# Reciprocal roots on VectorE in the closing stage, attention weights prepared during the sort

**Profile.** One profiled execution on the slowest core, in us unless ns is written; L12 is line 12 of the kernel. 1 busy time (PEld: TensorE's weight loads), 2 busy tenths in 40 slices (PEclk: granted clock), 3 DMA queues, 4 the chain that ended last, 5 costly groups with the idle time before them and its releaser, 6 DMA issues. The chain is left out here.

```text
span 3769.4 us, 43902 instructions
## 1 busy us (share of the span) xinstructions
PE 3058.5 (81%) x13746; PEld 2374.8 (63%) x13746; DVE 2554.0 (68%) x5178; ACT 1929.0 (51%) x5472; POOL 2657.5 (71%) x2356
## 2 busy tenths in 40 slices
PE   5899989898854888884899999999999999998000
PEld 4677767676643656553677777777777777776000
DVE  6698777768653656553456777777778777777367
ACT  3666666666423454552455555555555555554012
POOL 3577787778437775775777777777777777776484
PEclk9999999898956778886999999999999999999555
DMA  2000000010112211111122323332333223331733
GB/s 96 9 23 20 23 20 23 20 34 23 34 74 61 43 40 41 32 22 43 49 61 77 76 68 82 80 91 64 84 84 85 74 66 84 85 83 36 149 106 76
DMA packets 176063, 220.37 MB, mean 58 GB/s; under 512 B 112467, under 2 KB 142610, under 8 KB 167922
## 3 DMA queue, kind: packets, MB, share of 16 engines
q10 hardware_dynamic: 23184, 121.65, 9.2%
q1 hardware_dynamic: 99106, 76.64, 7.5%
q0 software_dynamic: 53568, 19.73, 5.6%
HBM read 128.40 MB, written 71.06 MB: 53 GB/s over the span
## 5 line engine op out<-in xcount | busy, mean ns | idle before, releaser
L1541 POOL DMA_INDIRECT gathered<-scratch_node_src,gather_index x1280 | 1253.7, 979 | 405.7 <-issue 389.8
L1603 PE MATMUL rows_ps<-table_plane,window_hot 128*128 128x512 f32 x6144 | 1483.9, 400 | 29.6 <-ACT quarter_rows L1708 22.2
L1603 PEld LDWEIGHTS rows_ps<-table_plane,window_hot 128*128 128x128 f32 x6144 | 1151.2, 189 | 357.2 <-issue 62.2
L389 PE MATMUL conv_out<-conv_in,w_conv 128*128 128x512 f32 x3600 | 900.8, 414 | 154.1 <-DVE conv_in L194 99.4
L389 PEld LDWEIGHTS conv_out<-conv_in,w_conv 128*128 128x128 f32 x3600 | 703.5, 196 | 350.6 <-issue 127.7
L1655 ACT ACTIVATE near_squared<-source_rows,window_rows 128x256 f32<-128x256 f32 x768 | 348.5, 502 | 457.4 <-PE rows_ps L1603 457.0
L1789 DVE TENSOR_SCALAR window_hot<-source_rows,window_rows 128x256 fp32r<-128x256 f32 x768 | 250.2, 367 | 300.8 <-PE rows_ps L1603 299.2
L1804 DVE COPY_PREDICATED rows_ps<-window_bits,rows_ps 128x512 f32<-128x512 int32 (+1 forms) x768 | 427.3, 556 | 17.9 <-PE rows_ps L1603 4.7
L226 DVE TENSOR_TENSOR keys<-keys 128x1024 f32<-128x1024 f32 x232 | 332.5, 1474 | 40.1 <-DMA keys<-keys 37.2
L1658 ACT ACTIVATE window_hot<-near_squared,one_column 128x512 fp32r<-128x512 f32 x384 | 277.6, 723 | 12.5
L480 ACT ACTIVATE relu<-relu,stat 128x128 f32<-128x128 f32 (+1 forms) x384 | 158.5, 503 | 169.8 <-POOL stat L551 169.8
(11 more groups left out here) (336 smaller groups left out, 4368.1 us busy)
## 6 DMA issues: line engine op xcount, KB each, us to landing
source_rows<-scratch_src_rows ACTq DMA_DIRECT2D x32, 1536.0 KB
scratch_edge_state<-state ACTq DMA_DIRECT2D x32, 768.0 KB
gathered<-scratch_node_src,gather_index POOLq DMA_INDIRECT x1280
scratch_expert_out<-expert_out ACTq DMA_DIRECT2D x16, 1024.0 KB, 4.0
ring<-gathered SPq DMA_DIRECT2D x32, 400.0 KB, 2.9
x_raw<-in_x_dram ACTq DMA_DIRECT2D x16, 768.0 KB, 4.2
scratch_res<-normed ACTq DMA_DIRECT2D x16, 512.0 KB, 2.7
res_group<-scratch_res SPq DMA_DIRECT2D x16, 512.0 KB, 6.6
```

What stands on the lines that cost most here:

```text
L389: m = nc.tensor.matmul(out[:, bank, :].rearrange("p (b j) -> p b j", j=J), wt(a), src[par][:, b, :, dd, kh:kh + J], start=(i == 0 and q == ...
L1541: pool.indirect_dma_start(stage[par][:, f, :], None, d["node_src"], off(ap=idx[par][:, f:f + 1], axis=0))\
L1603: m = mm(gps[b % 2][:, t, :], pick_hot[b % 2][:, k, 128 * t:128 * t + 128], planes[plane][:, k, :, :].rearrange("p h c -> p (h c)"), start ...
```

**Timings so far.**

| | us |
|---|---|
| time, median of 3 (lowest, highest) | 3774.37 (3774.24, 3775.44) |
| profiled execution, its time | 3771.28 |
| its span | 3769.4 |
| tokenizer and sort, to | 1110 |
| closing stage, from | 3525 |
| busy in the span: PE, DVE, POOL, ACT | 3058.5, 2554.0, 2657.5, 1929.0 |
| granted TensorE clock, mean of full speed | 0.892 |

**Reference program.**

```python
h = tokenizer(x)                       # three convolutions with layernorms, then res @ out_w + out_b
h = h + attention(layernorm(h))        # one local head, seven linear heads, MLP with gelu
h = h + mixture(layernorm(h))          # below

def mixture(x):                        # x: 16384 nodes x 64
    hh = (x @ W_gat).reshape(M, HEADS, NUM_EXPERTS)
    e = leaky_relu(a_src[src] + a_dst[dst])          # 262144 edges and one loop per node
    alpha = segment_softmax(e, dst)
    agg = segment_sum(hh[src] * alpha, dst) + b_gat
    scores = layernorm(agg).reshape(M, HEADS, NUM_EXPERTS).mean(1)
    g = softmax of the two highest scores, 0 elsewhere
    return sum over experts of g[ex] * (gelu(x @ W1[ex] + b1[ex]) @ W2[ex] + b2[ex])
```

**Patch.** The root of the closing stage's variance is computed on VectorE, from a first guess by integer operations and three Newton steps; GpSimd issues only its 128 fetches. Own rows and scores of each node are stored by the attention stage in a second, contiguous copy of 24 values a node, and the closing stage reads that. ScalarE weights two groups in the chunks of three or four groups. Loads and preparation of the attention weights move from the start of the attention stage into the tokenizer stage: the transfers behind the keys, the VectorE part ahead of the sort's first pass, the matmuls behind the fourth step, and their sums between two sort passes. The weights lie in one shared tile that the graph stage's scans use later. Two banks are counted ahead of the last convolution instead of four.

```diff
-EARLY_BANKS = 4
+EARLY_BANKS = 2
...
+            def weights_ready():
+                v = nc.vector
+                dve.wait_ge(S("w_in"), 16 * 14)
+                v.tensor_scalar(w_qkv_g[:, :, :], w_qkv[:, :, :], cols[:, 0:1], None, ALU.mult).then_inc(S("prep"), 1)
+                v.tensor_scalar(w_1g[:, :], w_1[:, :], cols[:, 2:3], None, ALU.mult).then_inc(S("prep"), 1)
+                v.tensor_copy(shift1[:, :], cols[:, 1:2].broadcast_to([128, 128])).then_inc(S("prep"), 1)
+                v.memset(w_node[:, :, :].rearrange("p i c -> p (i c)"), 0.0).then_inc(S("cleared"), 1)
+                dve.wait_ge(S("cleared"), 1)
+                for i in range(2):
+                    rows = slice(LAT * i, LAT * (i + 1))
+                    v.tensor_copy(w_node[rows, i, 4:20], w_gat[rows, :]).then_inc(S("prep"), 1)
+                for k in range(2):
+                    v.tensor_tensor(att_tmp[:, k, :], w_gat[:, :], w_att[:, k, :], ALU.mult).then_inc(S("prep"), 1)
+                dve.wait_ge(S("prep"), 7)
+                for k in range(2):
+                    for i in range(2):
+                        rows = slice(LAT * i, LAT * (i + 1))
+                        v.tensor_reduce(w_node[rows, i, 20 * k:20 * k + 4], att_tmp[rows, k, :].rearrange("p (h e) -> p h e", e=4), AX.X, ALU.add).then_inc(S("prep"), 1)
+                dve.wait_ge(S("prep"), 11)
+                v.tensor_copy(hid_b[:, :], cols[:, 4:6]).then_inc(S("w_ready"), 1)
+            def weight_sums():
+                v = nc.vector
+                dve.wait_ge(S("bias_ps"), 1)
+                v.tensor_copy(qkv_b[:, :, :].rearrange("p k c -> p (k c)"), prep_ps[:, 0:256]).then_inc(S("prep"), 1)
+                v.tensor_copy(qk_bc[:, :], prep_ps[:, 256:258]).then_inc(S("prep"), 1)
+                v.tensor_tensor(hid_b[:, :], prep_ps[:, 258:260], hid_b[:, :], ALU.add).then_inc(S("prep"), 1)
             def between():
...
+                    if at == 18:
+                        weight_sums()
...
             cur[0] = 1
+            weights_ready()
             for level in range(1, LOG_E + 1):
...
+            for t, name in ((ident, "c_ident"), (headmask, "c_headmask"), (w_out, "out_w"), (w_proj, "w_proj"),
+                            (w_1, "w_mlp1"), (w_gat, "w_gat"), (cols, "norm_cols")):
+                sp.dma_start(t[:, :], d[name]).then_inc(S("w_in"), 16)
+            for i in range(2):
+                sp.dma_start(w_2[:, :, i, LAT * i:LAT * (i + 1)], d["w_mlp2"]).then_inc(S("w_in"), 16)
+            sp.dma_start(w_qkv[:, :, :], d["w_qkv"]).then_inc(S("w_in"), 16)
+            for t, name in ((out_b, "out_b"), (proj_b, "proj_b")):
+                sp.dma_start(t[:, :], d[name].partition_broadcast(128)).then_inc(S("w_in"), 16)
+            for k in range(2):
+                sp.dma_start(w_att[:, k, :], d[f"att{k}"].partition_broadcast(128)).then_inc(S("w_in"), 16)
...
+            mm, one = nc.tensor.matmul, dict(start=True, stop=True)
+            pe.wait_ge(S("w_ready"), 1)
+            for k in range(2):
+                mm(prep_ps[:, 128 * k:128 * k + 128], shift1[:, :], w_qkv[:, k, :], **one)
+                mm(prep_ps[:, 256 + k:257 + k], w_qkv[:, k, :], cols[:, 1:2], **one)
+            for m in range(2):
+                last = mm(prep_ps[:, 258 + m:259 + m], w_1[0:LAT, 128 * m:128 * (m + 1)], cols[0:LAT, 3:4], **one)
+            last.then_inc(S("bias_ps"), 1)
...
+            for i in range(2):
+                for m in range(2):
+                    pool.memset(w_2[:, m, i, LAT * (1 - i):LAT * (2 - i)], 0.0).then_inc(S("w_halves"), 1)
...
@@ attention @@
+                    sp.dma_start(d["node_rows"][:, bass.ds(g * GB * 24, GB * 24)], tabg[par][:, :, :].rearrange("p b c -> p (b c)")).then_inc(S(f"table_out{par}"), 16)
...
-            pe.wait_ge(S("w_in"), 16 * 14)
-            pe.wait_ge(S("w_ready"), 1)
...
-            pe.wait_ge(S("bias_sb"), 1)
...
-            for i in range(2):
-                for m in range(2):
-                    pool.memset(w_2[:, m, i, LAT * (1 - i):LAT * (2 - i)], 0.0).then_inc(S("pool_ready"), 1)
-            pool.wait_ge(S("w_in"), 16 * 14)
-            pool.wait_ge(S("pool_ready"), 6)
+            pool.wait_ge(S("pool_ready"), 2)
...
-            dve.wait_ge(S("w_in"), 16 * 14)
-            dve.wait_ge(S("pool_ready"), 6)
-
-            v.tensor_scalar(w_qkv_g[:, :, :], w_qkv[:, :, :], cols[:, 0:1], None, ALU.mult).then_inc(S("prep"), 1)
...
-            v.tensor_copy(stA[:, 0, :], con[:, 0, :]).then_inc(S("bias_sb"), 1)
+            dve.wait_ge(S("pool_ready"), 2)
...
@@ mix_experts @@
-        own = n.sb("own_row", [128, B, CH])
-        dst = n.sb("own_dst_scores", [128, B, HEADS])
+        rows24 = n.sb("own_rows", [128, B, CH + HEADS])
+        own, dst = rows24[:, :, 0:CH], rows24[:, :, CH:]
...
+        by_act = [[g for g in range(b.start // GB, b.stop // GB)][-2 if b.stop - b.start > 2 * GB else -1:] for b in chunks]
...
-            sp.dma_start(own[:, :, :], d["node_src"].rearrange("(b t) c -> t b c", t=128)).then_inc(S("rows_in"), 16)
-            sp.dma_start(dst[:, :, :], d["node_dst"].rearrange("(b t) c -> t b c", t=128)).then_inc(S("rows_in"), 16)
+            sp.dma_start(rows24[:, :, :], d["node_rows"].rearrange("t (b c) -> t b c", c=CH + HEADS)).then_inc(S("rows_in"), 16)
...
+            def rsqrt(to, x, whole, part):
+                did(v.tensor_scalar(whole.bitcast(I32), x.bitcast(I32), 1, None, ALU.logical_shift_right))
+                ready()
+                did(v.tensor_copy(part, whole.bitcast(I32)))
+                ready()
+                did(v.tensor_scalar(to.bitcast(I32), part, -1.0, float(0x5F3759DF), ALU.mult, ALU.add))
+                ready()
+                for _ in range(3):
+                    did(v.tensor_tensor(part, to, to, ALU.mult))
+                    ready()
+                    did(v.scalar_tensor_tensor(part, part, -0.5, x, ALU.mult, ALU.mult))
+                    ready()
+                    did(v.scalar_tensor_tensor(to, part, 1.5, to, ALU.add, ALU.mult))
+                    ready()
...
-                v.tensor_scalar(var, var, 1.0 / 16, EPS, ALU.mult, ALU.add).then_inc(S("variance"), 1)
-                if q:
-                    mix(last_group(chunks[q - 1]), weighted=True)
-                dve.wait_ge(S("rstd"), q + 1)
+                did(v.tensor_scalar(var, var, 1.0 / 16, EPS, ALU.mult, ALU.add))
+                ready()
+                rsqrt(rstd, var, pen, mean)
...
             for q, b in enumerate(chunks):
+                if q:
+                    for g in by_act[q - 1]:
+                        mix(g, weighted=True)
                 gates(q, b)
                 ready()
                 dve.wait_ge(S(f"h_in{q}"), 16)
                 dve.wait_ge(S(f"y_in{q}"), 16)
                 v.tensor_copy(one[:, 0, b], one[:, 2, b]).then_inc(S("mix_weights"), 1)
-                for g in range(b.start // GB, last_group(b)):
+                for g in range(b.start // GB, by_act[q][0]):
                     mix(g)
-            mix(last_group(chunks[-1]), weighted=True)
+            for g in by_act[-1]:
+                mix(g, weighted=True)
 
         @block.scalar
...
-                for sample in range(last_group(b) * GB, b.stop):
-                    for ex in range(EXPERTS):
-                        m = act.activation(y[:, sample, ex, :], y[:, sample, ex, :], ACT.Identity, scale=top[:, sample, ex:ex + 1])
-                m.then_inc(S(f"mixed{last_group(b)}"), 1)
+                for g in by_act[q]:
+                    for sample in range(g * GB, (g + 1) * GB):
+                        for ex in range(EXPERTS):
+                            m = act.activation(y[:, sample, ex, :], y[:, sample, ex, :], ACT.Identity, scale=top[:, sample, ex:ex + 1])
+                    m.then_inc(S(f"mixed{g}"), 1)
...
-            pool.memset(con[:, 0, :], -0.5).then_inc(S("pow_constant"), 1)
-            pool.wait_ge(S("pow_constant"), 1)
-
-            MEANWHILE = 14
-
-            def fetch(q, first, last=B):
-
-                for b in range(chunks[q].start, chunks[q].stop)[first:last]:
-                    pool.indirect_dma_start(seg[:, b, :], None, d["edge_state"], bass.IndirectOffsetOnAxis(ap=end_i[:, b:b + 1], axis=0))\
+            for q, b in enumerate(chunks):
+                for k in range(b.start, b.stop):
+                    pool.indirect_dma_start(seg[:, k, :], None, d["edge_state"], bass.IndirectOffsetOnAxis(ap=end_i[:, k:k + 1], axis=0))\
                         .then_inc(S(f"ends{q}"), 16)
-
-            fetch(0, 0)
-            for q, b in enumerate(chunks):
-                if q + 1 < len(chunks):
-                    fetch(q + 1, 0, MEANWHILE)
-                pool.wait_ge(S("variance"), q + 1)
-                nc.gpsimd.tensor_tensor(one[:, 3, b], one[:, 2, b], con[:, 0, b], ALU.pow).then_inc(S("rstd"), 1)
-                if q + 1 < len(chunks):
-                    fetch(q + 1, MEANWHILE)
...
@@ program @@
```

(61 more changed lines are left out.)

**Outcome.** The kernel now needs 0.77% less time.

| | before | after |
|---|---|---|
| time, median (lowest to highest), us | 3774.3 (3774.18 to 3775.44) | 3746.07 (3742.41 to 3747.05) |
| profiled execution, its time, us | 3771.28 | 3747.05 |
| its span, us | 3769.4 | 3745.1 |

The ratio of the times is 0.9923, with a 95% interval from 0.9907 to 0.9939. The kernel is 28.2 us faster by the medians and 24.3 us by the two spans, since the profiled execution of before was faster than the timed ones beside it, and that of after the slowest of its four.

A forecast was written before the change was run, and what follows sets the result against it. The prediction had the change act in three places, each on a chain that sets the end: closing stage 17, attention 11, tokenizer and sort 4 less 3, together 29 us, so about 3746 us, with a range of 3735 to 3757.

The forecast's parts named there:

- 17 us for the closing stage: Closing stage: last gates begin about 15 us earlier and run 1.5 us shorter, 17 us saved.
- 11 us for the attention stage: Attention stage: GpSimd's lookups could begin at about 1111 instead of 1122.13, moving the whole stage forward by 11 us.
- 4 less 3 us for the tokenizer stage: Tokenizer and sort: two early banks save 4 us, the weights' preparation ahead of the sort adds about 3 us.
- Both ways in which the prediction had them cost: Closing stage: five 23.2 us powers stand between GpSimd's fetches, and VectorE sits idle 33.4 us for them; both go.
- the second group on ScalarE: Closing stage: VectorE loses four multiplies but must wait for ScalarE's second group, at 7.7 us a group; no net given.
- 15 predicted: Closing stage: the last gates begin about 15 us earlier.
- The contiguous rows: Closing stage: contiguous own rows only free the first chunk's landing, in part; no size of their own.
- The last fetch: Closing stage, GpSimd: the last fetch comes 19 us earlier, from four powers of 4.6 us.
- probably kept: Ahead of the sort: the preparation's about 3 us on VectorE probably stay as a cost, minus 3.
- the last convolution moves forward by 10 us: Tokenizer's end: the last split needs only the shifted rows of 1056.3 instead of starting at 1067.31.
- the 4.4 us that the prediction gave to every bank: Tokenizer's end: six banks of about 4.4 us behind the last convolution take most of its 10 us back.
- The way to the other side: Ahead of the sort: waiting for weight transfers costs over 40 us across sixteen groups, ending at 3786 us; slower by over 0.2%: 0.02.

**Why the prediction came out right in its total, and which terms were off.**

The prediction was 3746 us, 29 us faster: 17 us for the closing stage, 11 us for the attention stage and 4 less 3 us for the tokenizer stage. Measured were 3746.07 us.

**Main cause: the closing stage, 17.4 us of the 24.3 us between the two traces.** It went from 243.3 to 225.9 us, and with the closing change alone the kernel took 3761.4 us, a ratio of 0.9959 to before, with a closing stage of 226.3 us. Within it the gain comes from taking the five powers off GpSimd: with them alone put back the stage took 247.1 us, 21.2 us more. Both ways in which the prediction had them cost were there. Five idle powers at the old places, for which nothing waited, made the stage 6.7 us longer, as the fetches of the third chunk landed that much later. The remaining 14.5 us, by subtraction, are VectorE's wait for a root queued behind fourteen fetches. That wait was 43.5 us in all with the powers put back; against it stand the twelve operations on VectorE, 2.63 us for a chunk of 24 tiles and 2.87 us for one of 32 (2.7 predicted). The parts add up: 21.2 us for the powers and 1.5 us for the contiguous rows, less 5.4 us for the second group on ScalarE, is 17.3 us, beside 17.4 measured.

**Also as predicted in the closing stage:** the last gates began 16.0 us earlier after the first fetch (15 predicted) and ran 1.4 us shorter (1.5). The contiguous rows were called a part of the first chunk's landing only: reading them strided again made the stage 1.5 us longer. The last fetch was to come 19 us earlier and came 23.1 us earlier. Four powers stood between the fetches, not five, 19.3 us in all; the rest is that the 128 fetches themselves took 136.3 us instead of 140.5.

**Left open in the prediction: the second group on ScalarE.** It had VectorE lose four multiplies and wait for the second group, and did not say which is larger. The wait is. With one group per chunk on ScalarE the stage took 220.5 us, 5.4 us less, and the kernel 3743.28 us. VectorE's wait for ScalarE fell from 24.7 to 2.9 us. This part of the change is a loss that the powers' gain covers.

**Attention stage: 11 us predicted, 9.2 kept.** The prediction moved the whole stage forward by as much as GpSimd's first lookup. The first lookup came 11.0 us earlier in the stage, as forecast, but the first normalisation behind 32 lookups only 9.2 us (42.8 us after the stage's start against 52.0). The first two lookups now run beside VectorE's conversions of the keys (three operations, 1108.51 to 1112.64 us) and take 2.18 and 1.67 us instead of 0.94. The Trainium skill, SBUF — State Buffer, section "SBUF: two separate sides", says that a GpSimd DMA cannot write its descriptors while a VectorE instruction in a two-port mode holds the shared port; the two slow lookups agree with that, and no run here moved VectorE's work to prove it. Behind the first normalisation nothing more is saved: at a granted clock of 0.60 in the last full step it takes 630.7 us to the graph stage's first gather without the early preparation and 630.4 to 631.7 us with it.

**What the sum left out is TensorE's clock.** The profiled kernel before had a granted clock of 0.76 in the last full attention step, the changed one 0.60, and its stage was only 5.6 us shorter. This does not come from the change: programs that are the same up to the closing stage took 670.5 us for the attention stage with 0.60 and 664.3 us with 0.75, and three more with 0.60, one of them without the copy of the rows, took 673.2 to 674.5 us. The times of the changed kernel go with the clock of the whole execution, 0.893 for 3747.05 us and 0.895 for 3742.41 us; in which stage the timed ones differ is not recorded. What decides the clock in an execution stays open.

**Tokenizer stage: 4 less 3 us predicted, 1.8 measured, both parts too large.** The preparation of the weights on VectorE took 2.4 us ahead of the sort and was absorbed in its waits for GpSimd's rows: the split at 118.60 us before came at 118.74, and the counting began at 1043.13 instead of 1042.87 us. The three microseconds "probably kept" were not kept. The two banks moved behind the last convolution saved 1.3 us and not 4: from the first count to the next stage it took 65.3 us, and 66.6 us with four banks ahead. Over all traces that is 65.3 to 65.6 us against 66.6 to 67.4 us, so 1 to 2 us. The step that failed is the split's own duration: "the last convolution moves forward by 10 us" was 6.65 us (1069.36 to 1062.71), as the split took 6.1 us instead of 1.9. It ran beside GpSimd's normalisation: the cast that starts at 1056.52 lasts until 1059.33, just past the GpSimd operation that ends at 1058.78, and the subtraction until 1062.61, past the one that ends at 1061.53. The same section of the Trainium skill calls the shared port pair an exclusive lock, "not a bandwidth split", which these two ends agree with. The trace of before already had both prices. Eight of its sixteen casts of 1024 columns took 2.86 to 2.90 us instead of 0.69, and the bank that stood beside this normalisation took 10.2 us, not the 4.4 us that the prediction gave to every bank.

**The way to the other side did not come.** The prediction feared that a wait for the fourteen weight transfers ahead of the sort would put the splits out of step with the convolutions. They were in before the sort's first pass: VectorE's preparation followed its last key operation without a pause, at 42.62 us, and the splits kept their places.

The total was right because the misses are small and partly offset each other: the closing stage gave 17.4 us, attention 9.2 at a like clock and the tokenizer 1.8, and the graph stage took 0.6 us more. Together this is 27.8 us, against 28.2 by the medians and 29 predicted. Four more traces, of one chip and all with a clock of 0.60 in the last full step, agree: three kernels with the early preparation and two early banks reached the closing stage 12.2 to 12.6 us sooner than the one with the closing change alone, where these terms of the prediction give 12. The clock was in no term of the sum and is worth some 6 us between two executions, so that the medians meet the sum this closely is in part luck.

**What to carry to other kernels.**

Ask of a slow operation on a shared queue for two prices: what it delays behind it, and how long its own consumer waits behind what was queued ahead. Here a chain of twelve tiny VectorE operations (2.6 to 2.9 us) beat one GpSimd power of 2.9 to 5.5 us by 21 us over five chunks, and the queue ahead of the power was the larger part. When such a wait goes, look again at work that was moved to another engine to fill it: with two groups on ScalarE VectorE waited 24.7 us for it, more than for anything else once the first chunk's rows were there. And price an instruction that is moved forward by what its neighbours do at the new place, not by its duration at the old one. Like instructions elsewhere in the same trace can have that price.

**What the runs showed of the hardware.**

- A power on GpSimd costs by its columns: 1.7 us for 8, 2.9 to 3.8 us for 16, 4.2 us for 24 and 5.5 us for 32 columns of 128 partitions, about 0.17 us a column for the wide ones, also when it runs on constants. A dependent VectorE operation on 24 columns costs 0.21 to 0.22 us with its wait in most cases, and 0.22 to 0.23 us on 32.
- A cast of 1024 columns on VectorE took 2.81 us instead of 0.69, and a subtraction 3.24 instead of 1.23, beside GpSimd operations of 1024 columns. Four comparisons of 512 columns took 8.81 us in such company, and each ended about 0.28 us behind the GpSimd operation that ran beside it.
- ScalarE weights 64 pieces of 64 columns in 15.38 us, 0.24 us a piece, although each is listed with 0.33 us: the listed durations overlap.
- Programs that are the same up to there ran their last full attention step at a granted clock of 0.75 in one execution and 0.60 in another, and the eight matmuls of 512 columns there took 3.70 or 6.52 us. The attention stage took 6.2 us more in the second.
